# Softmax over two steps per instruction in a chunked cross-attention kernel

### What is the reference?

```python
# N=16, C=256, T=2048, H=8, Dh=32, CHUNK=64; k and v both come from ctx
q, k, v = proj(x_or_ctx, Wq/Wk/Wv, bq/bk/bv)         # all three from ctx here
scores = jnp.einsum('bnqhd,bnkhd->bnhqk', qh, kh) * scale
scores = scores + jnp.where(km > 0, 0.0, NEG)
attn = jax.nn.softmax(scores, axis=-1)
out = jnp.einsum('bnhqk,bnkhd->bnqhd', attn, vh).reshape(N, T, C)
out = (out @ W_out.T + b_out).transpose(0, 2, 1) * masks + x
mu = jnp.mean(out, axis=2, keepdims=True)
var = jnp.mean(jnp.square(out - mu), axis=2, keepdims=True)
out = (out - mu) * jax.lax.rsqrt(var + EPS)
```

### What does the change do?

Maximum, subtraction, exponential, sum, reciprocal and normalisation are each issued once for two steps, on 1024 elements per partition, where they were issued twice on 512. The maximum and the subtraction of both steps run in the even step, sum, reciprocal and normalisation in the odd step. P has three buffers of two steps in place of four of one. The split of P after the transpose (`pt_hi`, `pt_lo`), the transposes and the matmuls stay as they are, step by step.

```diff
+PAIRS = 3
-        row_max = [sb(f"row_max{i}", [P, 8], F32) for i in range(2)]
-        row_sum = [sb(f"row_sum{i}", [P, 8], F32) for i in range(2)]
-        row_inv = [sb(f"row_inv{i}", [P, 8], F32) for i in range(4)]
-        probs = [sb(f"probs{i}", [P, 4 * P], F32) for i in range(4)]
+        row_max = [sb(f"row_max{i}", [P, 16], F32) for i in range(2)]
+        row_sum = [sb(f"row_sum{i}", [P, 16], F32) for i in range(2)]
+        row_inv = [sb(f"row_inv{i}", [P, 16], F32) for i in range(2)]
+        probs = [sb(f"probs{i}", [P, 8 * P], F32) for i in range(PAIRS)]
...
         def by_row(tile):
-            return tile[:, :].rearrange("p (b a) -> p b a", b=2)
+            return tile[:, :].rearrange("p (a k) -> p a k", k=CHUNK)
+        def pair_of(at, lag=0):
+            r = scores_of(at, lag)
+            return None if r is None or r % 2 else r
+        def probs_of(r):
+            return probs[r // 2 % PAIRS]
+        def probs_block(r, k):
+            first = k // G * UNIT + r % 2 * (UNIT // 2) + k % G * P
+            return probs_of(r)[:, first:first + P]
...
 # GpSimd
-                r = scores_of(at, 1)
+                r = pair_of(at, 1)
-                    wait(pool, at, inv_done, SB, r + 1)
-                    pool.tensor_tensor(p3, p3, inv, ALU.mult).then_inc(normed, 1)
+                    wait(pool, at, inv_done, SB, r + 2)
+                    inv = row_inv[r // 2 % 2][:, :].unsqueeze(2).to_broadcast([P, 16, CHUNK])
+                    pool.tensor_tensor(by_row(probs_of(r)), by_row(probs_of(r)), inv, ALU.mult).then_inc(normed, 2)
...
 # ScalarE
-                r = scores_of(at)
+                r = pair_of(at)
-                    wait(act, at, shifted, SB, r + 1)
-                    nc.scalar.activation(probs[r % 4][:, :], probs[r % 4][:, :], ACT.Exp, scale=1.0 / Q_GAIN).then_inc(exp_done, 1)
+                    wait(act, at, shifted, SB, r + 2)
+                    nc.scalar.activation(probs_of(r)[:, :], probs_of(r)[:, :], ACT.Exp, scale=1.0 / Q_GAIN) \
+                        .then_inc(exp_done, 2)
...
 # VectorE
-                r = scores_of(at)
+                r = pair_of(at)
                 if r is not None:
-                    wait(dve, at, scored, SB, r + 1)
-                    dve.tensor_reduce(by_row(row_max[r % 2]), s_rows(r), AX.X, ALU.max).then_inc(max_done, 1)
-                r = scores_of(at, 1)
+                    wait(dve, at, scored, SB, r + 2)
+                    dve.tensor_reduce(row_max[r // 2 % 2][:, :], by_row(s_bank), AX.X, ALU.max).then_inc(max_done, 2)
+                    wait(dve, at, max_done, SB, r + 2)
+                    wait(dve, at, turned, SB, r - 2 * PAIRS + 2)
+                    dve.tensor_tensor(by_row(probs_of(r)), by_row(s_bank),
+                                      row_max[r // 2 % 2][:, :].unsqueeze(2).to_broadcast([P, 16, CHUNK]),
+                                      ALU.subtract).then_inc(shifted, 2)
+                r = pair_of(at, 1)
                 if r is not None:
-                    wait(dve, at, exp_done, SB, r + 1)
-                    dve.tensor_reduce(row_sum[r % 2][:, :], p3, AX.X, ALU.add).then_inc(sum_done, 1)
-                r = scores_of(at)
-                if r is not None:
-                    wait(dve, at, max_done, SB, r + 1)
-                    wait(dve, at, turned, SB, r - 3)
-                    dve.tensor_tensor(p4, s_rows(r), by_row(row_max[r % 2]).unsqueeze(3).to_broadcast([P, 2, 4, CHUNK]),
-                                      ALU.subtract).then_inc(shifted, 1)
-                r = scores_of(at, 1)
-                if r is not None:
-                    wait(dve, at, sum_done, SB, r + 1)
-                    wait(dve, at, normed, SB, r - 3)
-                    dve.reciprocal(row_inv[r % 4][:, :], row_sum[r % 2][:, :]).then_inc(inv_done, 1)
+                    wait(dve, at, exp_done, SB, r + 2)
+                    dve.tensor_reduce(row_sum[r // 2 % 2][:, :], by_row(probs_of(r)), AX.X, ALU.add).then_inc(sum_done, 2)
+                    wait(dve, at, sum_done, SB, r + 2)
+                    wait(dve, at, normed, SB, r - 2)
+                    dve.reciprocal(row_inv[r // 2 % 2][:, :], row_sum[r // 2 % 2][:, :]).then_inc(inv_done, 2)
...
 # TensorE
                         ins = nc.tensor.transpose(t_bank[:, k * P:(k + 1) * P],
-                                                  probs[r % 4][:, k * P:(k + 1) * P], ident[:, :])
+                                                  probs_block(r, k), ident[:, :])
```

More of the change, by code:

```diff
@@ L455, in step @@
                                            ctx_hi[v % 2][:, ci, :], ALU.subtract).then_inc(ctx_lo_done, 1)
-                r = scores_of(at, 1)
+                r = pair_of(at, 1)
                 if r is not None:
-                    wait(pool, at, inv_done, SB, r + 1)
-                    p3 = probs[r % 4][:, :].rearrange("p (a k) -> p a k", k=CHUNK)
-                    inv = row_inv[r % 4][:, :].unsqueeze(2).to_broadcast([P, 8, CHUNK])
-                    pool.tensor_tensor(p3, p3, inv, ALU.mult).then_inc(normed, 1)
+                    wait(pool, at, inv_done, SB, r + 2)
+                    inv = row_inv[r // 2 % 2][:, :].unsqueeze(2).to_broadcast([P, 16, CHUNK])
+                    pool.tensor_tensor(by_row(probs_of(r)), by_row(probs_of(r)), inv, ALU.mult).then_inc(normed, 2)
             all_steps(pool, step)
@@ L601, in step @@
-                r = scores_of(at)
-                if r is not None:
-                    p4 = probs[r % 4][:, :].rearrange("p (b a k) -> p b a k", b=2, k=CHUNK)
-                    wait(dve, at, max_done, SB, r + 1)
-                    wait(dve, at, turned, SB, r - 3)
-                    dve.tensor_tensor(p4, s_rows(r), by_row(row_max[r % 2]).unsqueeze(3).to_broadcast([P, 2, 4, CHUNK]),
-                                      ALU.subtract).then_inc(shifted, 1)
-                r = scores_of(at, 1)
```

### What did one profiled run look like?

One profiled execution on the slowest core, in us unless ns is written; L12 is line 12 of the kernel. 1 busy time (PEld: TensorE's weight loads), 2 busy tenths in 40 slices (PEclk: granted clock), 3 DMA queues, 4 the chain that ended last, 5 costly groups with the idle time before them and its releaser, 6 DMA issues.

```text
span 1128.5 us, 67619 instructions
## 1 busy us (share of the span) xinstructions
PE 1088.4 (96%) x29976; PEld 715.3 (63%) x29976; DVE 1034.6 (92%) x1906; ACT 852.1 (76%) x1482; POOL 882.6 (78%) x840
## 2 busy tenths in 40 slices
PE   6999999999999999999999999999999999999982
PEld 4666666666666666666666666666666666666651
DVE  4999999999999999999999999999999999999983
ACT  5777687777878778687787868778687787878764
POOL 2678788778778888788788778888788788778773
PEclk9999999999999999999999999999999999999987
DMA  4222243332423324243332434324243332423224
GB/s 131 69 70 87 81 137 100 118 114 86 151 85 120 115 97 144 80 136 103 117 121 80 143 88 125 115 97 144 79 136 103 114 120 85 152 84 119 87 70 150
DMA packets 66948, 122.86 MB, mean 109 GB/s; under 512 B 8288, under 2 KB 9312, under 8 KB 66656
## 3 DMA queue, kind: packets, MB, share of 16 engines
q1 hardware_dynamic: 66656, 118.52, 33.1%
HBM read 84.94 MB, written 33.55 MB: 105 GB/s over the span
## 4 chain that ended last, share of the span: by engine, by line
PE 93%; DVE 3%; issue 2%; ACT 1%; DMA 1%; POOL 0%; SPq 0%; ACTq 0%; DVEq 0%; POOLq 0%
PE ring_bank L692 42%; PE ring_bank L812 15%; PE t_bank L767 13%; PE o_bank L753 10%; PE s_bank L728 9%; PE s_bank L719 4%; DVE probs L607 1%; DMA w_rows<-in_L_xattn_W_in_dram 1%; ACT w_t L550 0%; DVE pt_lo L619 0%; DVE row_max L594 0%; DVE row_sum L600 0%; POOL z_sb L422 0%; DVE q_sb L587 0%; DVE stats L641 0%
## 5 line engine op out<-in xcount | busy, mean ns | idle before, releaser
L462 POOL TENSOR_TENSOR probs<-probs,row_inv 128x512 f32<-128x512 f32 x256 | 270.7, 1058 | 110.2 <-DVE row_inv L614 110.1
L507 ACT ACTIVATE pt_hi<-t_bank 128x512 f16<-128x512 f32 x256 | 154.6, 604 | 187.6 <-PE t_bank L767 187.6
L594 DVE TENSOR_REDUCE row_max<-s_bank 128x8 f32<-128x512 f32 x256 | 175.3, 685 | 49.4 <-PE s_bank L728 47.0
L428 POOL TENSOR_TENSOR v_sb<-v_whole,v_sb 128x512 f16<-128x512 f32 x128 | 148.4, 1159 | 70.2 <-ACT v_whole L501 68.7
L422 POOL TENSOR_TENSOR z_sb<-y_sb,x_sb 128x512 f32<-128x512 f32 x128 | 163.0, 1273 | 21.1 <-DVE y_sb L631 12.6
L607 DVE TENSOR_TENSOR probs<-s_bank,row_max 128x512 f32<-128x512 f32 x256 | 174.4, 681 | 0.0
L619 DVE TENSOR_TENSOR pt_lo<-t_bank,pt_hi 128x512 f16<-128x512 f32 x256 | 166.6, 651 | 8.1 <-ACT pt_hi L507 5.9
L767 PE MATMUL t_bank<-ident,probs 128*128 128x128 f32 x1024 | 168.9, 287 | 4.7 <-DVE pt_lo L619 3.0
L600 DVE TENSOR_REDUCE row_sum<-probs 128x8 f32<-128x512 f32 x256 | 173.0, 676 | 0.0
L454 POOL TENSOR_TENSOR ctx_lo<-ctx_raw,ctx_hi 128x512 f16<-128x512 f32 x127 | 145.6, 1168 | 30.5 <-ACT ctx_hi L475 30.3
L539 ACT ACTIVATE probs<-probs 128x512 f32<-128x512 f32 x256 | 162.7, 636 | 4.4 <-DVE probs L607 3.7
(11 more groups left out here) (62 smaller groups left out, 2147.8 us busy)
## 6 DMA issues: line engine op xcount, KB each, us to landing
ctx_raw<-in_ctx_dram SPq DMA_DIRECT2D x128, 256.0 KB, 3.1
x_sb<-in_x_dram SPq DMA_DIRECT2D x128, 256.0 KB, 3.1
mask<-in_mask_Bx1x_ff_dram SPq DMA_DIRECT2D x64, 256.0 KB, 3.2
out_dram<-w_rows SPq DMA_DIRECT2D x64, 256.0 KB, 2.4
out_dram<-w_t SPq DMA_DIRECT2D x64, 256.0 KB, 2.3
w_rows<-in_L_xattn_W_in_dram SPq DMA_DIRECT2D x3, 256.0 KB, 5.7
w_rows<-in_L_xattn_W_out_dram SPq DMA_DIRECT2D x1, 256.0 KB, 6.4
b_in_col<-in_L_xattn_b_in_dram SPq DMA_DIRECT2D x1, 3.0 KB, 5.1
```

Source lines behind the costliest of these rows:

```text
L462: pool.tensor_tensor(p3, p3, inv, ALU.mult).then_inc(normed, 1)
L594: dve.tensor_reduce(by_row(row_max[r % 2]), s_rows(r), AX.X, ALU.max).then_inc(max_done, 1)
```

### How fast was the old version?

| | before |
|---|---|
| time, median of 3 runs | 1131.5 us (1130.06 to 1132.67) |
| profiled execution: time, span | 1130.24 us, 1128.5 us |
| TensorE matmul (PE) busy | 1088.4 us, 96% |
| VectorE (DVE) busy | 1034.6 us, 92% |
| ScalarE (ACT) busy | 852.1 us, 76% |
| GpSimd (POOL) busy | 882.6 us, 78% |
| mean granted TensorE clock | 0.991 |
| chain that ended last, PE's share | 93% |

### What was predicted before the run?

The prediction took TensorE to bound the steady part; 4 us of waits for `pt_lo` plus 1.5 us from statistics, less under 1 us possibly regained at the end, gave 1136.5 us, range 1128.5 to 1147 (slower 0.62).

### What happened to the run time?

Change in run time: +2.0%.

| | before | after |
|---|---|---|
| median of 4 runs each | 1130.78 us | 1152.82 us |
| ratio, 95% interval | | 1.0204, 1.0169 to 1.0238 |
| span of the profiled execution | 1128.5 us | 1153.9 us |
| VectorE busy, 300 to 1000 us | 664.09 us | 661.61 us |
| TensorE busy, 300 to 1000 us | 697.03 us | 685.37 us |

A forecast was written before the change was run, and what follows sets the result against it.

The forecast's parts named there:

- `pt_lo` moves 0.46 us back behind the merged maximum and subtraction: Even step: the rest of the split of P starts 2.37 us after the maximum does, before 1.91, so 0.46 later.
- The attention matmuls start 0.03 us after the new end of `pt_lo`, so the slack is used up: Even step: `pt_lo` would end at 604.39, attention matmuls start at 604.42; 0 to 0.1 us new wait per pair.
- The term of 4 us: TensorE before the attention matmuls: new wait, say 0.03 us, in each of 128 pairs, 4 us.
- VectorE gets shorter by 0.25 us per pair, less two waits: VectorE, per pair of steps: joining saves some 0.25 us, less waits of subtraction on maximum and reciprocal on sum.
- VectorE's statistics delay the maximum once per batch, 1.5 us; the end gives back under 1 us: Statistics aggregation delays the maximum, 0.1 us in each of 16 batches, 1.5 us; kernel end may return under 1 us.

### Why was the prediction wrong?

The main cause of the 22 us: VectorE's conversion of the mask row, which the change does not touch, came to start just behind a GpSimd instruction and was held until that one ended. It took 1.28 us on average where it had taken 0.77, made every second pair's maximum 0.71 us late, and met a `pt_lo` that the change had put 0.59 us later; TensorE then stood about 0.35 us in every second pair. With the conversion alone moved to a place where GpSimd is idle, the merged kernel took 1131.67 us, 1.0014 times the kernel before; the merged kernel as it stood took 1152.82. The step of the prediction that failed is that the new place of `pt_lo` uses up the slack by itself, to the last 0.03 us. It leaves 0.35 us, and what used them up was the late maximum behind the held conversion.

- **"`pt_lo` moves 0.46 us back behind the merged maximum and subtraction": right in kind, under-sized.** From the start of the maximum to its end it took 2.55 us before and 3.14 after, 0.59 more. A merged maximum took 1.22 us (estimate 1.20), the subtraction starts only 0.08 to 0.1 us after its end, where a wait of 0.05 was put in, and `pt_lo` itself took 0.68 us behind the subtraction, not 0.64.
- **"The attention matmuls start 0.03 us after the new end of `pt_lo`, so the slack is used up": wrong.** Those first matmuls do not read that `pt_lo`. TensorE issues the odd step's half first, whose `pt_lo` is one step older; the half that needs the new one starts some 0.4 us later. In a late pair of the kernel before, `pt_lo` ended 0.21 us after the first attention matmul had started, and nothing stopped. Hence the order by itself costs nothing in the steady part: with the conversion moved or left out, `pt_lo` ended as long after the maximum as in the slow kernel, and the time was 1131.67 and 1130.03 us. The term of 4 us, a wait in each of 128 pairs, should have been none. Only at the start do the merged kernels' traces fall back once: the scores of the 6th pair end at 62.8 to 63.3 us with the conversion as it was, moved or left out, before at 60.6.
- **"VectorE gets shorter by 0.25 us per pair, less two waits": wrong in sign.** From the starts in the timelines, maximum, sum, subtraction and reciprocal took 1.90 us per step before (408.69 to 410.59), 3.80 a pair. Merged they take 1.31 + 1.15 + 1.29 + 0.17 = 3.92. Before, the two dependent couples were interleaved, so that each had another instruction between it and what it waited for; merged, they follow each other, and the second starts 0.08 us after the end of the first, where it had started 0.08 us before the end of its neighbour. The Trainium skill, VectorE: DVE Perf Modes, section Rules for kernel authors, advises to minimise the count of chained operations; here half the count bought nothing, and the measurement decides.
- **"VectorE's statistics delay the maximum once per batch, 1.5 us; the end gives back under 1 us": neither shows alone.** In these 16 pairs the maximum was 0.8 us late before, mostly at a pace of 8.40 us, and 1.1 us late after; with the conversion moved it came 0.14 us behind the scores, at the same pace of 8.40. From the scores of the 121st pair to the end it took 93.2 us before, 95.2 after and 93.6 with the conversion moved, so the end gave nothing back.
- **Left out altogether: whom VectorE meets in its new place.** The conversion takes 0.41 us alone. After the change 59 of its 64 executions began while a GpSimd instruction ran, 42 of them at most 0.04 us after its start, and as a rule ended 0.28 us after it; why the two starts fall so close together, no run shows. Before, it met GpSimd as well (63 of 64), but at other points of its work: it took 0.42, 0.76 or 1.31 us. Even 8 of its 512 columns took up to 1.16 us. The Trainium skill, SBUF — State Buffer, section Who interferes with whom, says that VectorE and GpSimd share a pair of ports, which a `tensor_scalar` can claim through a two-port mode, and that the one that comes second waits for the whole instruction of the other. The trace agrees in the wait: the end of the short form lay 0.03 us behind GpSimd's. Which mode the instruction ran in, no run here shows.
- **Neither cause alone gives the 22 us.** The merged kernel with the conversion moved away from GpSimd costs nothing that can be measured (1.0014, 0.9994 to 1.0034). The old order with 1.26 us of extra work in VectorE in every second pair took 1139.67 us against 1130.71, and its wait for `pt_lo` stayed at 3.9 us (3.3 before). The two orders differ in slack: TensorE is not held as long as lateness and the time from maximum to the end of `pt_lo` stay under 3.48 us, so the old order bears a maximum 0.94 us late, the merged one 0.35. In the trace of the old order with the extra work, 12 pairs of the steady part were later than 0.94 us and cost 3.0 us, and the last five pairs 2.4, of 6 us in all; the other 3 us of the median stay open.
- **It is not the sum of VectorE's work.** From 300 to 1000 us VectorE was busy 664.09 us before and 661.61 after, with idle time left in both, and in the slow kernel it stood waiting for scores in every other pair. The old order with the extra work kept it busy for 682.78 us and was still 13 us faster than the merged kernel. Position decided, not load.
- **Putting `pt_lo` ahead of the subtraction gave back 9 of the 22 us (1143.87 us), not all.** The exponential came later in turn, VectorE waited 24.3 us for it in 700 us, and with the conversion still held TensorE waited for a bank instead.

That the time would rise was forecast, but the reason given, the new order alone, does not raise it; it came out so by a second cause that the prediction did not contain, and so far the direction was luck. The range of 1128.5 to 1147 us missed the time by 6 us, because its upper end contained no such second cause.

### What carries over to other kernels?

Before counting the slack of an instruction that moves, find in the code which half of its consumer waits for it, and add the lateness that the engine already has in its worst repeated pair, not in its best. When instructions on VectorE or GpSimd are merged, look at those that are not touched and whose duration is not constant in the trace before (0.41 to 1.31 us here): they meet another engine, and a new schedule can put them at the worst point every time. Merging two interleaved dependent couples can lengthen the chain, since the other couple had covered the waits; and an instruction that gets held can be moved to where the other engine waits for this one.

### What did the runs show of the hardware that was not expected?

A VectorE conversion of 8 columns from SBUF to SBUF took 0.16 us or up to 1.16 us, by whether GpSimd had just begun an instruction of 1.16 us. Sums of 512 elements from the same tile, put behind it as filler, were not lengthened while a GpSimd instruction ran: two took 1.26 or 1.27 us throughout.
